# Expert stage in tiles of 256 rows instead of 128, with the second layer's weights stationary

**Profiler page.** One profiled execution on the slowest core, in us unless ns is written; L12 is line 12 of the kernel. 1 busy time (PEld: TensorE's weight loads), 2 busy tenths in 40 slices (PEclk: granted clock), 3 DMA queues, 4 the chain that ended last, 5 costly groups with the idle time before them and its releaser, 6 DMA issues.

```text
span 933.1 us, 28140 instructions
## 1 busy us (share of the span) xinstructions
PE 871.8 (93%) x11264; PEld 499.4 (54%) x11265; DVE 787.8 (84%) x1149; ACT 683.6 (73%) x1421; POOL 248.2 (27%) x256
## 2 busy tenths in 40 slices
PE   4866999998999999999999999899999999999996
PEld 2523444443454444445444444499999944444453
DVE  7988999997999999999999999844444499998773
ACT  4700888785888888888888888855555588877873
POOL 5771000002777200000000000022222267777300
PEclk9955999998999999999999999999999999998998
DMA  9997803037825032130303123022222151111051
GB/s 206 295 383 287 131 22 71 3 71 270 221 77 124 24 73 40 34 72 4 70 5 72 31 44 70 22 67 66 65 66 65 52 116 35 33 40 48 4 141 43
DMA packets 55471, 83.08 MB, mean 89 GB/s; under 512 B 9665, under 2 KB 32742, under 8 KB 55254
## 3 DMA queue, kind: packets, MB, share of 16 engines
q1 hardware_dynamic: 45192, 52.96, 24.0%
q0 software_dynamic: 9680, 28.26, 9.2%
q10 hardware_dynamic: 490, 0.29, 0.1%
HBM read 46.55 MB, written 34.93 MB: 87 GB/s over the span
## 4 chain that ended last, share of the span: by engine, by line
PE 74%; DVE 15%; DMA 4%; SPq 3%; issue 2%; POOL 1%; ACT 1%; DVEq 0%; ACTq 0%
PE ps L1199 26%; PE ps L1150 17%; DVE row_max L926 9%; PE ps L1128 9%; PE ps L1290 7%; PE ps L1299 7%; PE ps L1113 5%; SPq L466 3%; DVE w_sb L794 1%; DMA k_dram<-attn 1%; DMA qf<-max_dram 1%; DMA max_dram<-max_rows 1%; PE ps L1219 1%; PE ps L1283 1%; PE ps L1174 1%
## 5 line engine op out<-in xcount | busy, mean ns | idle before, releaser
L673 ACT ACTIVATE work<-ps 128x512 f32<-128x512 f32 x1024 | 555.3, 595 | 124.0 <-PE ps L1113 81.0
L926 DVE TENSOR_REDUCE row_max<-ps 128x1 f32<-128x1024 f32 x512 | 612.9, 1220 | 33.3 <-PE ps L1113 23.7
L1128 PE MATMUL ps<-kf,qf 60*128 60x512 bf16 (+4 forms) x1536 | 345.3, 321 | 16.4 <-DVE attn L785 8.2
L1150 PE MATMUL ps<-qf,kf 63*128 63x512 bf16 (+4 forms) x1536 | 338.5, 311 | 9.7 <-DMA qf<-max_dram 9.2
L1199 PE MATMUL ps<-work,vg 128*32 128x256 f32 x4096 | 330.0, 394 | 3.9 <-issue 3.4
L1150 PEld LDWEIGHTS ps<-qf,kf 63*128 63x128 bf16 x1536 | 92.0, 94 | 218.6 <-ACT work L673 178.6
L1113 PE MATMUL ps<-ahead_sb,diag 64*128 64x64 f16 x2560 | 194.2, 191 | 0.0
L1113 PEld LDWEIGHTS ps<-ahead_sb,diag 64*128 64x128 f16 x2560 | 160.3, 96 | 47.5 <-issue 3.9
L601 POOL DMA_DIRECT2D slot_y<-slot_out x71 | 38.4, 541 | 399.0 <-DVE slot_out L1039 398.8
L1128 PEld LDWEIGHTS ps<-kf,qf 60*128 60x128 bf16 x1536 | 106.5, 95 | 51.1 <-DVE row_max L926 22.8
L718 ACT ACTIVATE work<-ps,bias_cols 128x128 f32<-128x128 f32 x284 | 81.2, 368 | 61.9 <-PE ps L1290 61.9
(11 more groups left out here) (155 smaller groups left out, 469.2 us busy)
## 6 DMA issues: line engine op xcount, KB each, us to landing
qf<-q_dram SPq DMA_DIRECT2D x64, 192.0 KB, 5.2
kf<-k_dram SPq DMA_DIRECT2D x32, 192.0 KB, 6.0
vg<-v_dram SPq DMA_DIRECT2D x16, 384.0 KB, 7.4
slot_x<-picked POOLq DMA_DIRECT2D x1, 4608.0 KB, 15.3
slot_in<-slot_x SPq DMA_DIRECT2D x71, 64.0 KB, 1.8
slot_y<-slot_out POOLq DMA_DIRECT2D x71, 64.0 KB, 1.8
xn<-in_L_attn_x SPq DMA_DIRECT2D x8, 512.0 KB, 6.5
w_sb<-in_L_ffn_w POOLq DMA_DIRECT2D x2, 2048.0 KB
```

What stands on the lines that cost most here:

```text
L673: nc.scalar.activation(probs[:, slot % 2, h], ps[:, t % T_BANKS, :], ACT.Exp).then_inc(exp_done, 1)
L926: reduce(row_max[:, r % 2, h, qt % QT:qt % QT + 1], ps[:, pair(u):pair(u) + 2, :].rearrange("p b q -> p (b q)"), AX.X, ALU.max).then_inc(s ...
L1128: i = mm(bank[:, a - first:z - first], q[:, BEFORE if past else AFTER, :], kf[rows, hg, h // 2, a:z], start=n == 0, stop=n == len(parts_of ...
L1150: i = mm(bank[:, a - first:z - first], keys, qf[rows, hg, h // 2, AFTER if past else BEFORE, a:z], start=n == 0, stop=n == len(parts_of) - ...
```

**Timings so far.**

| what | value |
|---|---|
| device time, median of 3 | 934.25 us (932.6 to 937.36) |
| the profiled execution | 934.83 us, its span 933.1 us |
| TensorE busy with matmuls | 871.8 us (93%) |
| VectorE busy | 787.8 us (84%) |
| ScalarE busy | 683.6 us (73%) |
| TensorE busy from 680 to 720 us, inside the expert stage | 39.11 of 40 us, granted clock 1.00 |
| VectorE, ScalarE busy there | 19.30 and 23.44 of 40 us |

**Computes.**

```python
# x: (4, 1024, 128) float32; 16 heads of 8; 8 experts of 128 -> 512 -> 128; two experts for each row
xn = layernorm(x)
s = attention(xn, Wqkv, bqkv, Wout, bout)            # with ALiBi bias
n2 = layernorm(xn) * gamma + beta
w, idx = top_k(softmax(n2 @ gate_w), 2); w = w / sum(w)
cw = sum(w[..., None] * one_hot(idx, 8), axis=2)
h = gelu(einsum('bld,edh->eblh', n2, w1) + b1[:, None, None, :], approximate=False)
out_e = einsum('eblh,ehd->ebld', h, w2) + b2[:, None, None, :]
g = silu(einsum('ble,ebld->bld', cw, out_e) + xn)
out = x + s * g
```

**Change tried.** The tiles have 256 rows, and 39 of them are worked through. The second layer has w2 as the stationary side and the hidden values as the moving side, so its result has the output feature on the partitions; ScalarE adds b2 as a column while it copies the result to SBUF, TensorE turns it back in two pieces of 128, and VectorE copies it to the tile that is stored. VectorE also copies the expert's w2 to a small tile, as it did and does with w1, so TensorE reads no register any more. The buffers of the tiles lie in xn2, and b2 is loaded as columns with the other biases and no longer as rows.

```diff
--- before.py
+++ after.py
...
-NT = (2 * B * L) // P + E
+TILE = 2 * P
+NT = (2 * B * L) // TILE + E
 MT = NT - 1
 PLACES, NU = 4, 12
+BIAS_COLS = E * CH + 5 + E
...
-        slot_x = nc.dram_tensor("slot_x", (NT * P, D), F32, kind="Internal").ap()
-        slot_y = nc.dram_tensor("slot_y", (MT * P, D), F32, kind="Internal").ap()
+        slot_x = nc.dram_tensor("slot_x", (NT * TILE, D), F32, kind="Internal").ap()
+        slot_y = nc.dram_tensor("slot_y", (MT * TILE, D), F32, kind="Internal").ap()
...
-        b2_bc = sb("b2_bc", [P, E * D])
...
-        slot_in = sb("slot_in", [P, 4, D])
-        slot_out = sb("slot_out", [P, 4, D])
...
-        hidden = work[:, 0:2 * L].rearrange("p (s h) -> p s h", s=4)
+        hidden = work[:, 0:2 * L].rearrange("p (s c q) -> p s c q", s=2, c=CH)
         w1_tile = work[:, 2 * L:3 * L].rearrange("p (s h) -> p s h", s=2)
-        slot_t = work[:, 3 * L:3 * L + 2 * P].rearrange("p (s h) -> p s h", s=2)
+        w2_tile = work[:, 3 * L:4 * L].rearrange("p (s h) -> p s h", s=2)
+        slot_in, slot_out = (xn2[:, n * PLACES * TILE:(n + 1) * PLACES * TILE].rearrange("p (s c d) -> p s c d", s=PLACES, c=2)
+                             for n in range(2))
+        slot_t, y_t = (xn2[:, (2 * PLACES + 2 * n) * TILE:(2 * PLACES + 2 * n + 2) * TILE].rearrange("p (s q) -> p s q", s=2)
+                       for n in range(2))
...
-        TURN_BANK = 4
+        TURN_BANK, Y_BANK, BACK_BANK = 4, 5, 6
...
-                    sp.dma_start(slot_in[:, place], slot_x[bass.ds((NU * t + i) * P, P)]).then_inc(slot_in_done[place], 16)
+                    sp.dma_start(slot_in[:, place], slot_x[bass.ds((NU * t + i) * TILE, TILE)].rearrange("(p c) d -> p c d", c=2)).then_inc(slot_in_done[place], 16)
...
-                    pool.dma_start(slot_y[bass.ds((NU * t + i) * P, P)], slot_out[:, i % PLACES])\
+                    pool.dma_start(slot_y[bass.ds((NU * t + i) * TILE, TILE)].rearrange("(p c) d -> p c d", c=2), slot_out[:, i % PLACES])\
...
-            expert_regs = [act.alloc_register(f"act_expert{i}") for i in range(NU)]
-
-            def hidden_layers(t, count):
-                for i, e in enumerate(load_experts(act, expert_regs[0:count], NU * t)):
-                    act.wait_ge(hid_ps, NU * t + i + 3)
-                    act.wait_ge(y_ps, NU * t + i + 1)
-                    for c in range(CH):
-                        last = nc.scalar.activation(hidden[:, i % PLACES, c * P:(c + 1) * P], ps[:, i % 2, c * P:(c + 1) * P],
-                                                    ACT.Gelu, bias=bias_cols[:, bass.ds(e * CH + c, 1)])
-                    last.then_inc(hid_ready, 1)
-
+            expert_regs = [act.alloc_register(f"act_expert{i}") for i in range(NU + 1)]
+
+            def hidden_layer(t, i, e):
+                n = NU * t + i
+                act.wait_ge(y_ps, n + 3)
+                for c in range(CH):
+                    if c % 2 == 0:
+                        act.wait_ge(hid_ps, 2 * n + c // 2 + 5)
+                    last = nc.scalar.activation(hidden[:, i % 2, c], ps[:, 2 * (i % 2) + c // 2, c % 2 * TILE:(c % 2 + 1) * TILE],
+                                                ACT.Gelu, bias=bias_cols[:, bass.ds(e * CH + c, 1)])
+                last.then_inc(hid_ready, 1)
+
+            def slot_results(t, i, e):
+                n = NU * t + i
+                act.wait_ge(back_ps, n + 1)
+                act.wait_ge(y_ps, n + 5)
+                nc.scalar.activation(y_t[:, i % 2], ps[:, Y_BANK, 0:TILE], ACT.Identity,
+                                     bias=bias_cols[:, bass.ds(e + E * CH + 5, 1)]).then_inc(y_t_ready, 1)
+
+            def experts(t, count, last=False):
+                expert = load_experts(act, expert_regs[0:count if last else count + 1], NU * t)
+                for i in range(count):
+                    if not (last and i == count - 1):
+                        hidden_layer(t, i + 1, expert[i + 1])
+                    slot_results(t, i, expert[i])
+
+            hidden_layer(0, 0, load_experts(act, expert_regs[0:1], 0)[0])
             with act.Fori(0, ROUNDS) as t:
-                hidden_layers(t, NU)
-            hidden_layers(ROUNDS, REST)
+                experts(t, NU)
+            experts(ROUNDS, REST, last=True)
...
             def slot_copy(n, i, e):
 
-                dve.wait_ge(hid_ps, n + 1)
+                dve.wait_ge(hid_ps, 2 * n + 2)
                 v.tensor_copy(w1_tile[:, i % 2, :], w1_sb[:, bass.ds(e * H, H)])
+
+            def slot_columns(n, i):
+
                 dve.wait_ge(slot_turned, n + 5)
-                v.tensor_scalar(slot_t[:, i % 2, :], ps[:, TURN_BANK + i % 2, 0:P], bias_cols[:, E * CH + 3:E * CH + 4],
+                v.tensor_scalar(slot_t[:, i % 2, :], ps[:, TURN_BANK, 0:TILE], bias_cols[:, E * CH + 3:E * CH + 4],
                                 bias_cols[:, E * CH + 4:E * CH + 5], ALU.mult, ALU.add).then_inc(slot_t_ready, 1)
 
+            def second_weights(n, i, e):
+
+                dve.wait_ge(y_ps, n + 3)
+                v.tensor_copy(w2_tile[:, i % 2, :], w2_sb[:, bass.ds(e * H, H)]).then_inc(w2_ready, 1)
+
+            def slot_rows(t, i):
+
+                n = NU * t + i
+                dve.wait_ge(back_ps, n + 3)
+                if not (isinstance(n, int) and n < PLACES):
+                    dve.wait_ge(slot_out_done[i % PLACES], 16 * (NU // PLACES * t + i // PLACES))
+                v.tensor_copy(slot_out[:, i % PLACES].rearrange("p c d -> p (c d)"), ps[:, BACK_BANK, 0:TILE]).then_inc(y_ready, 1)
+
             def experts(t, count, last=False):
-                expert = load_experts(dve, expert_regs[0:count if last else count + 4], NU * t)
+                expert = load_experts(dve, expert_regs[0:count if last else count + 2], NU * t)
                 for i in range(count):
                     n = NU * t + i
+                    if not (isinstance(n, int) and n < 2):
+                        slot_rows(t, i - 2)
                     if not (last and i >= count - 2):
                         slot_copy(n + 2, i + 2, expert[i + 2])
-                    e = expert[i]
-                    dve.wait_ge(y_ps, n + 5)
-                    if not (isinstance(t, int) and n < PLACES):
-                        dve.wait_ge(slot_out_done[i % PLACES], 16 * (NU // PLACES * t + i // PLACES))
-                    tt(slot_out[:, i % PLACES, :], ps[:, 2 + i % 2, 0:D], b2_bc[:, bass.ds(e * D, D)], ALU.add).then_inc(y_ready, 1)
+                    if not (last and i == count - 1):
+                        second_weights(n + 1, i + 1, expert[i + 1])
+                    if not (last and i >= count - 2):
+                        slot_columns(n + 2, i + 2)
 
             dve.wait_ge(weights_in, 32)
             v.tensor_scalar(wout_sb[:], wout_sb[:], 0.5, None, ALU.mult)
             v.tensor_scalar(bout_bc[:], bout_bc[:], 0.5, None, ALU.mult).then_inc(halved, 1)
-            expert_regs = [dve.alloc_register(f"dve_expert{i}") for i in range(NU + 4)]
-            for i, e in enumerate(load_experts(dve, expert_regs[0:2], 0)):
+            expert_regs = [dve.alloc_register(f"dve_expert{i}") for i in range(NU + 2)]
+            first = load_experts(dve, expert_regs[0:2], 0)
+            for i, e in enumerate(first):
                 slot_copy(i, i, e)
+                slot_columns(i, i)
+            second_weights(0, 0, first[0])
             experts(0, NU)
             with dve.Fori(1, ROUNDS) as t:
                 experts(t, NU)
             experts(ROUNDS, REST, last=True)
+            for i in range(REST - 2, REST):
+                slot_rows(ROUNDS, i)
...
             def slot_turn(t, i):
                 pe.wait_ge(slot_in_done[i % PLACES], 16 * (NU // PLACES * t + i // PLACES) + 16)
-                pe.wait_ge(slot_t_ready, NU * t + i + 1)
-                turn(ps[:, TURN_BANK + i % 2, 0:P], slot_in[:, i % PLACES, :], ident[:]).then_inc(slot_turned, 1)
+                pe.wait_ge(slot_t_ready, NU * t + i + 2)
+                for c in range(2):
+                    last = turn(ps[:, TURN_BANK, c * P:(c + 1) * P], slot_in[:, i % PLACES, c], ident[:])
+                last.then_inc(slot_turned, 1)
 
             def first_layer(t, i):
                 n = NU * t + i
                 pe.wait_ge(slot_t_ready, n + 3)
                 pe.wait_ge(hid_ready, n + 1)
                 for c in range(CH):
-                    last = mm(ps[:, i % 2, c * P:(c + 1) * P], w1_tile[:, i % 2, c * P:(c + 1) * P], slot_t[:, i % 2, :],
-                              start=True, stop=True)
-                last.then_inc(hid_ps, 1)
-
-            def second_layer(t, i, e):
+                    last = mm(ps[:, 2 * (i % 2) + c // 2, c % 2 * TILE:(c % 2 + 1) * TILE], w1_tile[:, i % 2, c * P:(c + 1) * P],
+                              slot_t[:, i % 2], start=True, stop=True)
+                    if c % 2 == 1:
+                        last.then_inc(hid_ps, 1)
+
+            def second_layer(t, i):
                 n = NU * t + i
```

(61 more changed lines are left out.)

**Outcome.** New time over old: 1.0117, so slower.

The changed kernel takes 945.33 us (median of 4, 943.21 to 947.73) against 933.94 us (932.6 to 937.36) in the same comparison: a ratio of 1.0117, 95% interval 1.0075 to 1.0159, so it is 1.2% slower. The profiled execution took 943.21 us, its span 941.4 us.

A forecast was written before the change was run, and what follows sets the result against it. TensorE's passes, counted by columns, were taken to bound the expert stage: +17 us for tiles, -3.5 for loop boundaries, +1.5 for entry and tail, +15 at most, +11 if well packed, +13 taken; 947 us, range 940 to 954.

The forecast's parts named there:

- The pass cost: TensorE in the expert stage: a 256-column float32 pass starts about 0.22 us after the last, against 0.112 us for 128 columns.
- weight loads hide behind the columns: TensorE in the expert stage: loads already run beside the matmuls, so halving them per row gains nothing; columns count, 10% more.
- The other side of the forecast: Weight loads set the 0.112 us pitch, a 256-column pass needs 0.19 us, a tile 3.5 us, time about 932 us; faster 0.05.
- the stalls and ends: Expert stage: three loop boundaries instead of about six give back 3 to 4 us; longer first tile and tail add 1.5.
- the extra time of the tiles: Expert stage: 39 tiles of 3.85 to 3.97 us take 150 to 155 us against 135, entered as +17 at most.
- the give-back: Expert stage: 3 to 4 us returned by fewer loop boundaries without registers on TensorE, less 1.5 us for first tile and tail.

**Why the prediction was right, and which of its steps missed.**

The forecast was a slower kernel, 947 us in a range of 940 to 954; measured were 945.33 us, 1.2% slower (0.75 to 1.6%).

**The main cause: more columns and more turns on an engine that was already full.** The expert stage went from 144.8 to 155.4 us. Its 71 tiles of 128 rows at 1.89 us (134 us) became 39 tiles of 256 rows at 3.89 us (152 us), which is 17.5 us more, and 6.9 us of stalls and ends were given back. Two parts of the extra were undone on their own. With 36 tiles instead of 39, which is enough for these inputs and almost the rows of before, the kernel took 930.3 us and its stage 10.3 us less, 11.7 us with a clock drop at its entry taken out. That is a stage of 143.7 us, level with the 144.8 of before. With the second layer's result in rows again and no turn back, it took 936.6 us, a tile 3.73 us instead of 3.89. The padding is the larger part, an estimated 896 / 256 x 3.89 = 13.6 of the 17.5 us: a tile of one expert is filled up to 256 rows, so the worst case for which the loop is laid out grew from 9,088 to 9,984 rows.

**The pass cost was forecast well.** The estimate was 0.22 us for a float32 pass of 256 columns, from the durations of passes of 128 and 256 columns; measured are 0.216 us, twice the 0.112 us of 128 columns less 4%. The forecast also said that weight loads hide behind the columns. That held: with the second layer's loads doubled again, in the form with its result in rows, the layer took 1.78 us instead of 1.73. The Trainium skill, in "FP8 and Floating Point Precision", section "TensorE Precision Notes", says that true FP32 makes four passes through the array. By the estimate from that and one column a cycle at 2.4 GHz, which "TensorE: Matmul & The Clock Gate" has in "Step-by-step: what each phase is for", a 256-column matmul takes 4 x 256 / 2.4 = 427 ns. The trace agrees: its two recorded passes of 0.216 us make 432 ns.

**The other side of the forecast did not come.** It was that the weight load sets the distance of the 128-column passes, so that a pass of 256 columns would need only 0.19 us and the kernel would take 932 us. The 256-column passes start 0.216 us apart, almost twice as far as those of 128 columns.

**The step that missed: the stalls and ends.** The forecast gave back 3 to 4 us for loop boundaries and charged 1.5 us for entry and tail, 2 us net; 6.9 us net came back. Six stalls where loop rounds began, of together 5.4 us, vanished altogether, not only in the share of the fewer rounds. Each had cost more than its idle time: where one of 0.89 us stood, the second layers of two tiles started 703.15 - 700.01 = 3.14 us apart and not 1.89. The reason given, that TensorE reads no registers any more, was not enough. With w2 copied and the registers taken from TensorE in the kernel before, TensorE's own stall ahead of the turn went, but its stage stayed at 144.6 us: six waits of together 6.2 us (one of them, of 0.8 us, at the entry) were now for VectorE, whose own loop round leaves it idle for up to 2.0 us. What takes the last of them away is the longer tile. The changed kernel with nothing but its tiles set back to 128 rows, 2.00 us each, took 937.9 us, and TensorE waited between entry and end for VectorE or ScalarE, 2.3 us in six places as far apart as the loop rounds; with 256 rows and 3.89 us a tile, of which VectorE works 1.6 us, it waited at none. Why those six places cost 2.3 us and not the 5.4 us of before already at 128 rows, with the second layer turned and VectorE's work in another order, was not taken apart.

**The sum was loose, and part of its closeness is luck.** The forecast's own terms for the extra time of the tiles give 39 x 3.97 - 135 = 19.8 us at the top and 39 x 3.85 - 135 = 15.2 us at the bottom, not the 17 us that it called "at most"; measured are 17.5 us. Net of the 2 us given back that is 13 to 18 us, and not the 11 to 15 of which it took 13. Its 13 us stands for 15 us of tiles, 2.5 under the measured, and that made up for half of the 4.9 us by which the give-back was undersized. The stage was forecast 13 us longer and became 10.6 us longer; the medians differ by 11.4 us, so the forecast came out 1.7 us too high.

**Behind the stage the profiled run of before has 2.8 us more than the changed one, and a clock drop there that the changed one has not.** These are windows (length; TensorE, weight loads, VectorE, ScalarE, GpSimd busy with counts; granted clock; DMA share; GB/s) of the kernel before and, below, of the changed kernel 10 us later in the same attention code:

```profile
835.00:840.00 5.00, 3.35 (x35) 1.19 (x35) 5.00 (x7) 2.55 (x5) 4.84 (x3) 0.85 0.02 3
840.00:845.00 5.00, 5.00 (x48) 2.25 (x46) 3.53 (x3) 2.28 (x4) 4.10 (x4) 0.50 0.13 34
```

```profile
845.00:850.00 5.00, 3.29 (x40) 1.23 (x37) 5.00 (x7) 3.15 (x6) 4.84 (x4) 1.00 0.00 0
850.00:855.00 5.00, 4.99 (x73) 2.40 (x75) 5.00 (x5) 3.34 (x7) 4.25 (x4) 1.00 0.08 21
```

Both show a stretch in which VectorE is full and TensorE two thirds busy. Before, the granted clock then fell to 0.50, that is to 1.2 GHz, for 5 us; in the changed kernel it stayed at 1.00. The kernel before with w2 copied has no drop there either (its TensorE was busy for 4.62 us of 5 in that stretch), and was 3.2 us faster in the median with the same stage. The mean granted clock, which every run has, goes with the time: of the 31 runs of the kernel before, the three at 0.970 took 929.4 to 933.0 us and the slowest, at 0.960, took 937.6 us. The profiled run of the changed kernel was its fastest: it took 943.2 us at 0.969, and another 943.4 us at 0.971, while the other two took 947.2 and 947.7 us at 0.962. At 0.962 the kernel before took 934.4 to 935.1 us, so at like clocks the change costs 12 to 13 us, and the clock does not explain the loss. Why the drop comes in one execution and not in another was not tested, and with one profile of each kernel it stays open where in the other runs it comes.

**What to carry to other kernels.**

When TensorE is busy for the whole of a stage and float32 is streamed, count columns, not instructions or weight loads: halving the loads by a wider moving side bought 4% of a pass here, and rounding each group up to twice the size cost 10% more columns. A change of orientation that needs its result turned back costs a turn per 128 rows on the same full engine. And a stall that one engine shows at a loop boundary can be several engines' at once; look at each one's idle time of "issue" before removing the loads of one.

**What the runs showed of the hardware that was not expected.**

- VectorE was idle for 1.96 us at a loop round, where it loads 16 registers, with no wait that the profile shows. That was the kernel before with w2 copied and no registers on TensorE, and it cost TensorE 1.2 us at most each time.
- The granted clock can drop at the same point of the program in one profiled execution and not in another: at the entry of the expert stage, where TensorE does two short pairs of turns with idle times of over 1 us before each, it was 1.00 in the changed kernel, and with 36 tiles 0.68 from 605 to 610 us, where one layer took 3.10 us instead of 1.89.
- Small operations of VectorE grow severalfold in places where GpSimd multiplies and adds large tiles in attention. In the kernel before, the copy of 128x16 maxima takes 232 ns in the mean of all 32, and took 1.79 us at 832.75 us:

```profile
832.75 1.79 DVE L935 CAST max_cols<-row_max 128x16 bf16<-128x16 f32 x1
...
837.54 1.28 DVE L942 TENSOR_TENSOR max_cols<-max_rest,max_cols 128x16 bf16<-128x16 f32 x1
```

These delays stand just ahead of the clock drop of the kernel before; that they cause it is a guess. In the kernel with w2 copied one such operation took 1.21 us at 834.72 us, and no drop followed.
